# Second expert stage: sums turned by transpose mode, the expert bias by one bf16 matmul of split gates, the router in column tiles of 64

**Trace summary.** How to read it: one execution, slowest core, us unless ns; L and a number is a source line. 1 busy time by engine, 2 the same in 40 slices (tenths; PEclk the granted TensorE clock), 3 DMA queues, 4 the chain that set the end, 5 groups by cost and what they waited for, 6 DMA issues and landing times.

```text
span 11235.4 us, 222568 instructions
## 1 busy us (share of the span) xinstructions
PE 9594.6 (85%) x61736; PEld 6108.6 (54%) x61880; DVE 7733.0 (69%) x17649; ACT 5374.6 (48%) x12978; POOL 3389.0 (30%) x2225
## 2 busy tenths in 40 slices
PE   5977879787787968898898898898899899799799
PEld 2534435353443556755755755765765665665665
DVE  5877869687786924576576577577567567567567
ACT  2535335353443514465455455455455455455455
POOL 2534527253452701122122222222222222222212
PEclk8989989898898957899999999899999999899899
DMA  1222232222222232011011011002002002001001
GB/s 45 88 71 87 71 84 77 75 89 70 85 76 79 81 111 80 7 42 57 0 45 61 0 41 64 0 37 69 0 33 72 0 29 76 1 26 58 22 22 38
DMA packets 395312, 581.37 MB, mean 52 GB/s; under 512 B 45136, under 2 KB 179808, under 8 KB 393888
## 3 DMA queue, kind: packets, MB, share of 16 engines
q1 hardware_dynamic: 354816, 508.60, 14.8%
q10 hardware_dynamic: 36864, 67.13, 1.6%
q0 software_dynamic: 3328, 2.16, 0.1%
HBM read 273.59 MB, written 236.98 MB: 45 GB/s over the span
## 4 chain that ended last, share of the span: by engine, by line
PE 49%; issue 5%; DVE 5%; ACT 1%; DMA 1%; POOL 1%; SPq 0%; DVEq 0%; POOLq 0%; ACTq 0%
PE duo L1622 15%; PE bank L1526 8%; PE duo L1487 7%; PE bank L1472 4%; PE bank L1610 4%; PE bank L1609 3%; DVE upc_rem L1865 2%; PE bank L1588 2%; PE bank L1444 1%; PE bank L1571 1%; DMA S_in<-S_dram 1%; PE duo L1491 1%; ACT act_in L1663 1%; PE bank L1533 1%; ACT dnc L1679 0%
## 5 line engine op out<-in xcount | busy, mean ns | idle before, releaser
L1622 PE MATMUL duo<-experts,xh 128*128 128x512 f32 x4096 | 1955.5, 617 | 14.2 <-DVE x L2033 9.1
L1736 ACT ACTIVATE dnc<-duo,gate_std 128x128 f32<-128x128 f32 x4096 | 1165.5, 368 | 762.2 <-PE duo L1622 702.5
L1861 DVE SCALAR_TENSOR_TENSOR act_in<-act_in 128x532 f32<-128x532 f32 x1024 | 1021.2, 1006 | 666.1 <-ACT act_in L1663 666.1
L1774 POOL TENSOR_TENSOR dnc<-dnc 128x1024 f32<-128x1024 f32 x256 | 600.2, 2345 | 2676.6 <-ACT dnc L1736 2676.6
L1760 POOL TENSOR_TENSOR grp<-img,mean_all 128x1024 f32<-128x1024 f32 x128 | 365.0, 2852 | 2874.5 <-PE bank L1472 2052.8
L1622 PEld LDWEIGHTS duo<-experts,xh 128*128 128x128 f32 x4096 | 738.5, 194 | 861.8 <-issue 596.5
L685 PE MATMUL duo<-part_sum,ident 128*128 128x256 f32 x4096 | 1167.8, 389 | 33.0 <-DVE prod_all L986 19.5
L893 POOL TENSOR_TENSOR part_sum<-prod_all 128x512 f32<-128x512 f32 x768 | 1069.0, 1420 | 91.3 <-DVE prod_all L986 54.0
L1487 PE MATMUL duo<-up_mat,upc 128*128 128x266 f32 x4096 | 1085.8, 393 | 3.9
L2033 DVE SCALAR_TENSOR_TENSOR x<-duo,gate_std,x 128x128 f32<-128x128 f32 x3072 | 1056.9, 344 | 24.6
L986 DVE TENSOR_TENSOR prod_all<-bank,xn 128x512 f32<-128x512 f32 x1536 | 980.4, 675 | 88.1 <-remote 52.0
(11 more groups left out here) (292 smaller groups left out, 17754.5 us busy)
## 6 DMA issues: line engine op xcount, KB each, us to landing
x_res<-in_x SPq DMA_DIRECT2D x384, 256.0 KB, 2.8
x_dram<-x SPq DMA_DIRECT2D x256, 256.0 KB, 2.7
xT_dram<-x1T SPq DMA_DIRECT2D x256, 256.0 KB, 3.1
tok<-x_dram SPq DMA_DIRECT2D x256, 256.0 KB, 3.0
tok<-img SPq DMA_DIRECT2D x128, 512.0 KB, 3.1
out<-res ACTq DMA_DIRECT2D x256, 256.0 KB, 2.0
x_in<-in_x SPq DMA_DIRECT2D x128, 256.0 KB, 2.7
S_dram<-logits SPq DMA_DIRECT2D x16, 2048.0 KB, 16.9
```

Source lines behind the costliest of these rows:

```text
L1622: mm = t.matmul(exp_ps[q % 2][:, h, :], xh[p][:, q // ROWS, q % ROWS * 128:q % ROWS * 128 + 128], experts[:, 4 * h:4 * h + 4, :].rearrange ...
L1736: ins = a.activation(ya[k][:, q % ROWS, e - DVE_EXPERTS, :], exp_ps[q % 2][:, e // 4, (e % 4) * 128:(e % 4) * 128 + 128], ACT.Copy, scale= ...
L1774: g_.tensor_tensor(ya[k][:, :, 0:2, :], ya[k][:, :, 0:2, :], ya[k][:, :, 2:4, :], ALU.add).then_inc(y_chain, 1)
L1861: v.scalar_tensor_tensor(out=z, in0=z, scalar=SLOPE, in1=z, op0=ALU.mult, op1=ALU.max)\
```

**Timings so far.**

- median of 3 runs: 11238.49 us (11236.98 to 11245.46)
- profiled execution: 11237.12 us
- its span: 11235.4 us
- PE busy: 9594.6 us (85%)
- PEld busy (weight loads, beside PE): 6108.6 us (54%)
- DVE busy: 7733.0 us (69%)
- ACT busy: 5374.6 us (48%)
- POOL busy: 3389.0 us (30%)

**Reference program.**

```
t = tokens(x)                      # 8 x 16384 x 128
z = layernorm(t)
p = softmax(z @ router_w + router_b)            # 8 experts
top_p, top_i = top_k(p, 2);  top_p /= sum(top_p)
out[n] = sum_k top_p[n,k] * (z[n] @ expert_w[top_i] + expert_b[top_i])
x = from_tokens(t + out)
```

**Patch.** The matmul of the sums with the identity runs in transpose mode. The gates are written as six bf16 groups (high part three times, rest twice, last part once) padded to 64 columns for each row; four bf16 transposes turn them, two rows at a time. The expert bias is split into three bf16 parts once at the start and laid out against the six groups by twelve small DMAs; one bf16 matmul over 128 partitions then adds the bias, in place of an f32 one over 32 partitions. VectorE gets four more operations in the routing chain of every octet. The router's matmul of a row is cut into two of 64 columns.

```diff
-            gateTs = pair("gateTs", [ROWS * E1, 2, 128])
+            gate6 = pair("gate6", [128, OCTET, GP], BF16)
+            gate_rest = pr2
+            gateTs = pair("gateTs", [128, ROWS, 128], BF16)
...
-            ROUTES = 25
+            ROUTES = 29
...
+                    sp.dma_start(eb_in, expert_b).then_inc(ld_eb, 16)
+                    sp.wait_ge(eb_chain, 5)
+                    sp.wait_ge(gate_blank, 3)
+                    for q in range(2):
+                        for k, part in enumerate(EB_PARTS):
+                            at = q * GP + k * E1
+                            sp.dma_start(ebias6[at:at + E1, q, :], eb_part[:, part, :]).then_inc(mv_eb, 16)
...
+                    pe.wait_ge(mv_eb, 16 * 2 * len(EB_PARTS))
...
-                                for k in range(2):
-                                    mm = t.transpose(gT_ps[:, k, :], gate[p1_][:, k * ROWS:k * ROWS + ROWS, :]
-                                                     .rearrange("p q e -> p (q e)"), ident[:])
+                                for k in range(ROWS):
+                                    mm = t.transpose(gT_ps[:, k, :], gate6[p1_][:, 2 * k:2 * k + 2, :]
+                                                     .rearrange("p q e -> p (q e)"), ident_b[:])
...
-                                    mm = t.matmul(lg_ps[:, q, :],
-                                                  xh[p][:, q // ROWS, q % ROWS * 128:q % ROWS * 128 + 128],
-                                                  router[:], start=True, stop=True)
+                                    for at in range(0, 128, COLS):
+                                        mm = t.matmul(lg_ps[at:at + COLS, q, :],
+                                                      xh[p][:, q // ROWS, q % ROWS * 128 + at:
+                                                            q % ROWS * 128 + at + COLS],
+                                                      router[:], start=True, stop=True)
...
-                                t.matmul(out_ps[:, at], acc[k][:, q, :], ident[:], start=True, stop=False)
-                                mm = t.matmul(out_ps[:, at], ebias[:, q, :], gateTs[p][:, k, :],
+                                t.matmul(out_ps[:, at], acc[k][:, q, :], ident[:], start=True, stop=False,
+                                         is_transpose=True)
+                                mm = t.matmul(out_ps[:, at], ebias6[:, q % 2, :], gateTs[p][:, 2 * k + q // 2, :],
                                               start=False, stop=True)
...
                                 link(v.tensor_tensor(gate[p][:], P, spread(p1), ALU.mult))
                                 link.ready()
+                                parts = gate6[p][:].rearrange("p q (k e) -> p q k e", e=E1)
+                                link(v.tensor_copy(parts[:, :, 0:3, :], gate[p][:].unsqueeze(2)
+                                                   .to_broadcast([128, OCTET, 3, E1])))
+                                link.ready()
+                                link(v.tensor_tensor(gate_rest[:], gate[p][:], parts[:, :, 0, :], ALU.subtract))
+                                link.ready()
+                                link(v.tensor_copy(parts[:, :, 3:5, :], gate_rest[:].unsqueeze(2)
+                                                   .to_broadcast([128, OCTET, 2, E1])))
+                                link.ready()
+                                link(v.tensor_tensor(parts[:, :, 5, :], gate_rest[:], parts[:, :, 3, :], ALU.subtract))
+                                link.ready()
                                 dve.wait_ge(act_part, done(n * OCTET - OCTET - 1))
                                 link(v.tensor_tensor(gate_std[p][:], gate[p][:], spread(rstd8[p]), ALU.mult))
```

More of the change, by code:

```diff
@@ L35 @@
 COLS = 64
+GP = 64
+EB_PARTS = (0, 1, 2, 0, 1, 0)
 SLOPE, GAIN = 0.2, float(np.sqrt(2.0).astype(np.float32))
@@ L142, in metaformer_kernel @@
         ident = sb("ident", [128, 128])
+        ident_b = sb("ident_b", [128, 128], BF16)
         center = sb("center", [128, 128])
@@ L165, in metaformer_kernel @@
         desc8 = sb("desc8", [128, E1])
-        ebias = sb("ebias", [ROWS * E1, ROWS, 128])
         pooledT = sb("pooledT", [128, B, E0])
@@ L214, in metaformer_kernel @@
             desc_i = tb("desc_i", [128, E1], mybir.dt.int32)
-            n_zero = 9
+            n_zero = 8
             small = [(gw, gate_w), (w2n, w2.rearrange("(c k) o -> c k o", k=TAPS)),
@@ L223, in metaformer_kernel @@
             groups = [0, 1, 2, 4, 5, 6, 7]
-            n_loads = len(small) + 3 * len(groups) + ROWS
+            n_loads = len(small) + 3 * len(groups)
             filled = n_zero + 12 + 4 * FT
@@ L230, in _ @@
                     g = nc.gpsimd
-                    for t, v in ((w1x, 0.0), (gamma_rep, 0.0), (beta_rep, 1.0), (ebias, 0.0), (stack_rows, 0.0),
+                    for t, v in ((w1x, 0.0), (gamma_rep, 0.0), (beta_rep, 1.0), (stack_rows, 0.0),
                                  (ones_t, 1.0), (zeros_t, 0.0), (ones_b, 1.0), (ones_m, 1.0)):
@@ L286, in _ @@
                         sp.dma_start(beta_rep[at, :], in_beta.rearrange("(e a) -> e a", a=1)).then_inc(s_load, 16)
-                    for q in range(ROWS):
-                        sp.dma_start(ebias[q * E1:q * E1 + E1, q, :], expert_b).then_inc(s_load, 16)
                 @block.vector
@@ L296, in _ @@
                     link(v.tensor_scalar(center[:], ident[:], -1.0 / C, None, ALU.add))
+                    link(v.tensor_copy(ident_b[:], ident[:]))
                     link(v.tensor_copy(slots16[:], slots_i[:]))
@@ L1283, in metaformer_kernel @@
             gate_std = pair("gate_std", [128, OCTET, E1])
-            gateTs = pair("gateTs", [ROWS * E1, 2, 128])
+            gate6 = pair("gate6", [128, OCTET, GP], BF16)
+            gate_rest = pr2
+            gateTs = pair("gateTs", [128, ROWS, 128], BF16)
+            eb_in = upc[0][0:E1, 0, 0:128]
+            eb_rest = upc[0][0:E1, 1, 0:128]
+            eb_part = upc[1][0:E1, 0, 0:192].bitcast(BF16).rearrange("e (k c) -> e k c", k=3)
+            ebias6 = tb("ebias6", [128, 2, 128], BF16)
             acc = [t[:].rearrange("p (q c) -> p q c", q=ROWS) for t in x2]
@@ L1298, in metaformer_kernel @@
             ld_experts = nsem("ld_experts")
+            ld_eb = nsem("ld_eb")
+            eb_chain = nsem("eb_chain")
+            mv_eb = nsem("mv_eb")
+            gate_blank = nsem("gate_blank")
             w_centred = nsem("w_centred")
@@ L1351, in metaformer_kernel @@
             lg_ps = bank[2][:, 0:OCTET * E1].rearrange("p (q e) -> p q e", e=E1)
-            gT_ps = bank[2][0:ROWS * E1, 128:384].rearrange("p (k t) -> p k t", k=2)
+            gT_ps = bank[2][:, 128:384].bitcast(BF16).rearrange("p (k t) -> p k t", k=ROWS)
             out_ps = bank[3]
@@ L1802, in _ @@
                         dve.wait_ge(ld_rs[h], 16)
+                    for t_ in (ebias6, gate6[0], gate6[1]):
+                        v.memset(t_[:], 0.0).then_inc(gate_blank, 1)
+                    dve.wait_ge(gate_blank, 3)
+                    dve.wait_ge(ld_eb, 16)
+                    link = Chain(dve, eb_chain, 0)
+                    link(v.tensor_copy(eb_part[:, 0, :], eb_in))
+                    link(v.tensor_tensor(eb_rest, eb_in, eb_part[:, 0, :], ALU.subtract))
+                    link(v.tensor_copy(eb_part[:, 1, :], eb_rest))
+                    link(v.tensor_tensor(eb_rest, eb_rest, eb_part[:, 1, :], ALU.subtract))
+                    link(v.tensor_copy(eb_part[:, 2, :], eb_rest))
                     dve.wait_ge(w_centred, 3)
```

**Estimate beforehand.** TensorE bounds the stage before, VectorE after: 19.8 us of work plus 1.7 us of waits and collisions make 21.5 us an octet, 2.2 us less, times 128 is 282 us. Predicted 10,960 us, range 10,830 to 11,090.

**Effect.** Run time went up by 0.56%.

The changed kernel takes 11307.16 us (median of 5 runs, 11285.02 to 11318.99) against 11241.28 us of the kernel before in the same comparison: a ratio of 1.0056, 95% interval 1.0041 to 1.007. It is slower by 66 us, where 282 us less had been forecast. TensorE has 484 us less to do, and the kernel is slower all the same.

A forecast was written before the change was run, and what follows sets the result against it.

The forecast's parts named there:

- 1.7 us for all waits and collisions: Expert stage, VectorE: an estimate of 1.7 us an octet for waits and new collisions with GpSimd's additions.
- TensorE bounds the stage and loses 5.3 us an octet: Expert stage: TensorE busy 357.5 of 360 us; sums and bias fall from 7.7 to at most 2.4 us an octet.
- The router, taken as even: TensorE's router matmuls, twice the instructions at half the width: no change in time claimed.
- the transposes of the gates, taken as even too: Four bf16 gate transposes on TensorE: no change in time claimed.
- Four operations add 1.0 us an octet to VectorE: VectorE's routing chain: four operations of about 0.25 us each ahead of its last one, giving 19.8 us of work.
- The octet then lasts 21.5 us: Expert stage: VectorE becomes the bound; the octet goes from 23.7 to 21.5 us, 282 us less over 128.
- The way to the slower side: Routing chain: new operations held behind 2.3 us GpSimd additions, 3 us an octet over the output's gain; 11,350 us; slower 0.04.

**Why the prediction was wrong.**

The prediction said that TensorE bounds the expert stage, that it loses some 5.3 us an octet, that VectorE becomes the bound at 21.5 us an octet instead of 23.7 us, and that 282 us are gained in all. The kernel became 66 us slower.

**The main cause** is two losses that VectorE's loop and TensorE's new idle time brought. The step that failed is the length of the octet, 19.8 us of work on VectorE and 1.7 us for all waits and collisions: it left both losses out. Octets of the changed kernel last 24.5 us on the mean. VectorE waits for its own code at every return to the head of its expert loop, and TensorE runs at the lower clock for a while after its new wait for the gates. With both removed, the loop moved by 76 one-element memsets ahead of it and TensorE's wait filled with matmuls that nobody reads, the changed kernel took 11088.2 us, against 11307.2 us as it is and 11246.3 us for the kernel before. So the two cost 219 us together, and they turn a gain of 158 us into a loss. That the wait for code doesn't need the new arithmetic is shown by the kernel before: its loop moved by 46 instructions and nothing else, it went from 11245.8 to 11429.2 us.

- *TensorE bounds the stage and loses 5.3 us an octet.* Right in the sum, by luck in its terms. The sums and the bias went from 989.4 to 399.3 us, 4.6 us an octet and not 5.3: together they cost 3.1 us, where 2.4 us at most had been put, as a bias matmul at 192.3 us for 1024 is dearer than a token transpose at 148.4 us for 1024. The router, taken as even, gave the missing 0.7 us (250.4 to 160.2 us); the transposes of the gates, taken as even too, cost 0.1 us more (50.5 to 69.0 us).
- *Four operations add 1.0 us an octet to VectorE.* Right as a size: they take 0.26 and three times 0.23 us. With three of the four left out and the loop moved, the kernel took 11173.9 us, 78 us less than with all four (11252.3 us), 0.61 us an octet, with the low clock in both. They are on the path, as the prediction said.
- *The octet then lasts 21.5 us.* Too low even without the two losses: with both removed it lasts 22.6 us. VectorE is busy for 20.3 us of it, against 19.8 us in the sum; one 128x64 operation now takes 654 ns instead of 234 ns on the mean, which is 0.4 us; in the octet followed it ran beside a GpSimd addition. The other 2.3 us are waits, where waits and new collisions had been put at 1.7 us together; the largest is 1.1 us for ScalarE's `prb` (142.0 us in all), which stood there before the change as well. This term explains 11088 us against 10,960 us: 1.1 us times 128 is 141 us.
- *An engine that doesn't bound the stage costs nothing.* This was never written, but the 1.7 us for waits rest on it. TensorE's waits for the gates rose from 17.0 to 461.6 us, 3.6 us an octet; in the octet followed with the loop moved, the granted clock was 0.57 behind the wait, so most of that stretch passed at the lower of its levels, 1.2 GHz, the next four records took 3.36 us instead of 1.9 us, and VectorE, now the bound, waited 0.97 us for them. Without waits for code the idle wait costs 164 us (11252.3 against 11088.2 us), and 142 us of that are VectorE's waits for the products (186.7 against 45.0 us). The Trainium skill, page "TensorE: Matmul & The Clock Gate", section "What's actually happening", says that the throttled state is the default and that activity releases it. The trace agrees: a granted clock of 1.00 with the wait filled, 0.93 with it idle.
- *More instructions cost their own time and no more.* Nor was this written; the new operations were priced by their duration alone. Sixteen more instructions in a loop of 308, and 25 ahead of it, put VectorE's loop where each return to its head waits for code. There were 48 waits of 3.4 us in which VectorE waited for nothing that the profile names ("issue"), one instruction packet started in each of them, and the run moved 240 more such packets. With TensorE's wait filled they cost 205 us (11293.5 against 11088.2 us), 4.3 us a return, and nothing else differs between the two runs but 76 memsets ahead of the loop. The Trainium skill, page "Runtime: NRT & Kernel Launch", section "Instruction fetch mechanics", says that a taken branch whose target isn't in the window that is held forces a fetch; the packets in the waits at the loop's turn agree. By the same page 512 instructions fit for most engines, and both loops are shorter than that; the measurement shows that length alone doesn't decide: 308 instructions wait in one place and not in another, and so do 324.
- *The way to the slower side.* The prediction named the routing chain with GpSimd collisions, at 11,350 us. It had each of the four new operations held behind a GpSimd addition of 2.3 us. The time, 11307 us, came near by chance: the four took 0.23 to 0.26 us each, none was held, and leaving out three of them gave 78 us.

What stays open: why one place is safe and another isn't. Counted in the instruction listing of VectorE's stream, loops at 1128..1435, 1229..1552 and, in the run with three operations left out, 1229..1540 didn't wait; those at 1153..1476 and 1174..1481 did. All five fit blocks of 128 instructions of which three are held, and just as well blocks of 256 of which two are, if the first block begins some 60 to 100 instructions ahead of the listing. No run varied the place finely enough to tell.

**What to carry to other kernels.**

When a loop body grows, or code ahead of it, look at the instruction packets and at waits put to "issue" where the loop turns; if they appear at every return, move the loop by some dozens of instructions before judging the change, and try the same move on the kernel before. When work is taken from TensorE so that another engine becomes the bound, ask where its idle time will lie and what the first matmuls after it feed: a new gap of 3.6 us ahead of the row that the bounding engine waits for took back 164 us here. Losses that hide each other have to be removed together; each alone looked small here (14 and 55 us of 219).

**What was not expected of the hardware.**

- A VectorE loop of 308 or 324 instructions either runs with no waits for code or waits 3.4 to 3.6 us at each return, by its place in the stream alone: 182 or 183 against 415 to 422 instruction packets.
- More work can make a kernel faster: 14 useless matmuls an octet, 3.29 us of TensorE time, brought 164 us.
- Whether a TensorE wait of 3.6 us is followed by the low clock differs from octet to octet in the changed kernel (1.00 in one octet, 0.87 in the next, after the same wait), while with the loop moved by 76 instructions none of the octets was at 1.00 from end to end.
- The router in 64 column tiles, with twice the instructions, took 160.2 us instead of 250.4 us.
